# A recommender tower on one core: late tables and weights are loaded behind the first tile's turns, six tables are picked in the first round, and builds lead by fewer units

### What does this kernel compute?

```python
e = jnp.stack([tbl_f[ids[:, f]] for f in range(26)], axis=1)       # (2048, 26, 128)
sd = jnp.einsum('bfd,bd->bf', e, dense)
ss = jnp.einsum('bfd,bgd->bfg', e, e)
pairs = ss[:, iu, ju]                                              # upper triangle, k=1
z = jnp.concatenate([dense, sd, pairs], axis=1)
h = jnp.concatenate([z, dense], axis=1)                            # (2048, 607)
h = jnp.maximum(h @ W_top1 + b_top1, 0.0)                          # 512
h = jnp.maximum(h @ W_top2 + b_top2, 0.0)                          # 256
y = h @ W_top3                                                     # (2048, 1)
```

### What was edited?

In the first round six tables are picked instead of four, so three are gathered besides those that always are. SyncE now issues the loads of tables 6 to 8 and of the weights only once five groups of the first tile have been turned. The picks of the first tile are regrouped: 16, 16 and 16 parts before its gram instead of 16, 8 and 8, and 16 behind it instead of 24. Before a gram VectorE builds up to four units past the one in use (two for the second tile) instead of six; the six buffers stay. The splits of tables 6 to 8 move behind the first gram's copies on ScalarE and VectorE. In the last tile, the second layer of the tile before moves behind the gram on TensorE, and its third layer behind the last transposes on VectorE.

```diff
@@ -40,13 +40,16 @@
 TILES_IN_ALL = 16
 ROUNDS_IN_ALL = TILES_IN_ALL // 2
 
-EXTRA = [5, 0, 0, 0, 0, 0, 0, 0]
+EXTRA = [3, 0, 0, 0, 0, 0, 0, 0]
 
 
 STREAM = [(r, i, c) for r in range(ROUNDS_IN_ALL) for i in range(NP - EXTRA[r]) for c in range(PARTS_OF[i])]
 UNITS = [(r, i, h) for r in range(ROUNDS_IN_ALL) for i in range(NP - EXTRA[r]) for h in range(2)]
 UNIT_AT = {u: n for n, u in enumerate(UNITS)}
 UNIT_BUFFERS = 6
+
+
+FIRST_BUILT, SECOND_LEAD, LEAD = 7, 2, 4
 STAGES = 3
 EVEN_ROWS = 112
 COUPLES = [(r, j) for r in range(ROUNDS_IN_ALL) for j in range((NP - EXTRA[r] + 1) // 2)]
@@ -58,7 +61,7 @@
 GAP_Z, GAP_A, GAP_B, GAP_C, GAP_D, GAP_E = range(6)
 GAPS = 6
 AHEAD = 8
-BEHIND_FIRST_GRAM, BEHIND_GRAM = 24, 5
+BEHIND_FIRST_GRAM, BEHIND_GRAM = 16, 5
 ROUND_END = [sum(1 for (q, _, _) in STREAM if q <= r) for r in range(ROUNDS_IN_ALL)]
 
 
@@ -76,7 +79,7 @@
 
     behind = BEHIND_FIRST_GRAM if t == 0 else BEHIND_GRAM
     if t == 0:
-        return [16, 8, 8, 0, 0, behind]
+        return [16, 16, 16, 0, 0, behind]
     n = picks_before_gram(t) - picks_before_gram(t - 1) - (BEHIND_FIRST_GRAM if t == 1 else BEHIND_GRAM)
     n = max(n, 0)
     return [0, n // 4, n // 4, n - n // 4 * 2 - n // 7, n // 7, behind]
@@ -131,7 +134,9 @@
 
 def built_before_gram(t):
 
-    return min(units_used(t, GAP_D) + UNIT_BUFFERS, len(UNITS))
+    if t == 0:
+        return 2 * (NP - EXTRA[0]) + FIRST_BUILT
+    return min(units_used(t, GAP_D) + (SECOND_LEAD if t == 1 else LEAD), len(UNITS))
 
 
 def first_round(i):
@@ -355,8 +360,11 @@
             load_ids(3)
             load_table(5)
             load_dense(1)
+            load_ids(4)
+            load_ids(5)
+
+            sp.wait_ge(turned_full, 5)
             load_table(6)
-            load_ids(4)
             load_table(7)
             load_table(8)
             sp.dma_start(w1d2, w1_dense.rearrange("(a p) n -> p a n", a=2)).then_inc(w1d_landed, 16)
@@ -366,7 +374,7 @@
                 sp.dma_start(b1s[:, :], b1.rearrange("(c p) -> p c", p=P)).then_inc(weights_landed, 16)
             sp.dma_start(b2s[:, :], on_all(b2)).then_inc(weights_landed, 16)
             sp.dma_start(w3s[:, :], on_all(w3.rearrange("n o -> (n o)"))).then_inc(weights_landed, 16)
-            asked = 5
+            asked = 6
             for t in range(TILES):
                 if 1 < t + 1 < TILES:
                     load_dense(t + 1)
@@ -472,16 +480,15 @@
                 split_first(5)
                 keep_turned(0, 2)
                 keep_turned(0, 3)
-                split_first(6)
                 keep_ended(0, GAP_B, GAP_C)
                 for g in range(4, len(groups_of(0))):
                     keep_turned(0, g)
-                    if g == 4:
-                        split_first(7)
                 keep_ended(0, GAP_D)
                 keep_gram(act, nc.scalar.copy, 0, ACT_QUADRANTS, gram_kept_act)
+                split_first(6)
+                split_first(7)
+                pack(0)
                 split_first(8)
-                pack(0)
                 keep_held(0, GAP_E)
                 keep_pairs(0)
 
@@ -510,8 +517,10 @@
                 keep_turned(t, 0)
                 keep_turned(t, 1)
                 keep_ended(t, GAP_A, GAP_B)
+                keep_turned(t, 2)
+                keep_turned(t, 3)
                 relu_h1(t - 1)
-                for g in range(2, len(groups_of(t))):
+                for g in range(4, len(groups_of(t))):
                     keep_turned(t, g)
                 keep_gram(act, nc.scalar.copy, t, ACT_QUADRANTS, gram_kept_act)
 
@@ -599,17 +608,16 @@
                 build(2 * i)
                 build(2 * i + 1)
                 split_last(i)
-            build(2 * first_tables)
-            split_last(4)
-            build(2 * first_tables + 1)
-            build(2 * first_tables + 2)
-            split_last(5)
-            for u in range(2 * first_tables + 3, built_before_gram(0)):
+            built = 2 * first_tables
+            for u in range(built, built + 4):
                 build(u)
-            split_last(6)
             keep_blocks(0)
             fold(0)
+            split_last(6)
+            build(built + 4)
+            build(built + 5)
             split_last(7)
+            build(built + 6)
             split_last(8)
             dve.wait_ge(last_kept, NP)
             nc.vector.memset(vecs[2][:, :, VECS:SLOTS], 0.0).then_inc(zeroed, 1)
@@ -624,7 +632,6 @@
                     dve.wait_ge(weights_landed, 16 * WEIGHT_DMAS)
                 if t == LAST:
                     layer3(t - 2)
-                    layer3(t - 1)
                 keep_blocks(t)
                 if t < LAST:
                     fold(t)
@@ -636,6 +643,7 @@
             nc.vector.transpose(dots[:, 0:first, :], by_vec[:, 0:first, :]).then_inc(dots_ready, 1)
             nc.vector.transpose(dots[:, first:VECS, :], by_vec[:, first:VECS, :])
             nc.vector.transpose(dots[:, VECS:VECS + SHIFTS, :], by_vec[:, 0:SHIFTS, :]).then_inc(dots_ready, 1)
+            layer3(LAST - 1)
             layer3(LAST)
 
         @block.tensor
@@ -779,14 +787,14 @@
                 pick(t, GAP_A)
                 pick(t, GAP_B)
                 layer2(t - 2)
-                layer1(t - 1)
                 turn(t, 2)
                 turn(t, 3)
-                pe.wait_ge(z2_ready, t - 1)
-                layer2(t - 1)
+                layer1(t - 1)
                 for g in range(4, len(groups_of(t))):
                     turn(t, g)
                 grams(t)
+                pe.wait_ge(z2_ready, t - 1)
+                layer2(t - 1)
 
 
                 for m in range(M1):
```

### What does the profiler show before the change?

How to read it: one execution, slowest core, us unless ns; L and a number is a source line. 1 busy time by engine, 2 the same in 40 slices (tenths; PEclk the granted TensorE clock), 3 DMA queues, 4 the chain that set the end, 5 groups by cost and what they waited for, 6 DMA issues and landing times.

```text
span 391.4 us, 10429 instructions
## 1 busy us (share of the span) xinstructions
PE 341.7 (87%) x4190; PEld 328.0 (84%) x4190; DVE 286.7 (73%) x769; ACT 174.2 (45%) x440; POOL 271.4 (69%) x286
## 2 busy tenths in 40 slices
PE   0635689499998999999999999999999999999966
PEld 0624579499998999899999999899989999898856
DVE  3988189677888888888878878887888788835160
ACT  1244354244625445454535444355435363454542
POOL 5787777777777777777777777777777777776000
PEclk9996599699999999999999999999999999999998
DMA  5999943533244442535234433543343623222000
GB/s 141 226 238 223 231 135 82 102 72 94 68 81 89 88 81 71 103 78 101 72 78 85 93 77 78 100 83 89 76 81 82 101 66 74 52 58 55 3 2 1
DMA packets 24601, 36.31 MB, mean 93 GB/s; under 512 B 6662, under 2 KB 18310, under 8 KB 24554
## 3 DMA queue, kind: packets, MB, share of 16 engines
q1 hardware_dynamic: 15530, 17.15, 23.4%
q0 software_dynamic: 9024, 18.50, 19.3%
HBM read 35.62 MB, written 0.01 MB: 91 GB/s over the span
## 4 chain that ended last, share of the span: by engine, by line
PE 66%; DVE 17%; issue 6%; POOL 6%; DMA 3%; ACT 2%; DVEq 0%
PE picked L659 22%; DVE onehot L563 14%; PE gram L715 13%; PE pre L671 10%; PE small L682 7%; PE turned L696 7%; POOL rows L389 6%; PE pre L668 4%; DMA rows<-in_table,idx 2%; PE small L728 2%; DVE blocks L302 1%; ACT blocks L302 1%; DVE parts L550 1%; DMA idx<-in_ids 1%; DVE dots L579 1%
## 5 line engine op out<-in xcount | busy, mean ns | idle before, releaser
L389 POOL DMA_INDIRECT rows<-in_table,idx x282 | 271.2, 962 | 88.7 <-issue 77.1
L659 PE MATMUL picked<-onehot,parts 125*128 125x256 f32 x1156 | 156.4, 291 | 16.7 <-DVE parts L550 14.8
L659 PEld LDWEIGHTS picked<-onehot,parts 125*128 125x128 f32 x1156 | 145.5, 195 | 17.8 <-issue 16.5
L563 DVE TENSOR_SCALAR onehot<-idb,rowid_small 125x256 fp32r<-125x256 int32 x368 | 114.5, 380 | 28.2 <-PE picked L659 21.6
L715 PE MATMUL gram<-vecs 128*59 128x54 f32 x2048 | 66.8, 225 | 13.3 <-DVE blocks L302 9.7
L715 PEld LDWEIGHTS gram<-vecs 128*59 128x59 f32 x2048 | 62.8, 140 | 17.9 <-issue 11.7
L302 ACT COPY blocks<-gram 27x216 f32<-27x216 f32 x160 | 52.6, 329 | 48.3 <-PE gram L715 45.2
L408 ACT COPY vecs<-turned 128x512 f32<-128x512 f32 (+1 forms) x82 | 42.8, 575 | 53.9 <-PE turned L696 53.9
L563 DVE TENSOR_SCALAR onehot<-idb,rowid_large 125x256 fp32r<-125x256 int32 x210 | 65.6, 386 | 1.1 <-PE picked L659 1.1
L302 DVE COPY blocks<-gram 27x216 f32<-27x216 f32 x96 | 36.4, 385 | 40.1 <-PE gram L715 37.8
L696 PE MATMUL turned<-ident,rows 128*128 128x128 f32 x282 | 40.0, 277 | 12.5 <-DMA rows<-in_table,idx 12.5
(11 more groups left out here) (46 smaller groups left out, 117.2 us busy)
## 6 DMA issues: line engine op xcount, KB each, us to landing
idb<-in_picked_ids SPq DMA_DIRECT2D x30, 256.0 KB
rows<-in_table,idx POOLq DMA_INDIRECT x282, 2.6
vecs<-in_table SPq DMA_DIRECT2D x6, 448.0 KB
vecs<-in_table SPq DMA_DIRECT2D x3, 560.0 KB
dense_rows<-in_dense SPq DMA_DIRECT2D x16, 64.0 KB
idb<-in_picked_ids SPq DMA_DIRECT2D x7, 128.0 KB
w1p<-in_w_pairs SPq DMA_DIRECT2D x1, 702.0 KB
late<-in_w_dense SPq DMA_DIRECT2D x1, 512.0 KB, 11.3
```

What stands on the lines that cost most here:

```text
L389: pool.indirect_dma_start(rows[:, n % ROW_BUFFERS, :], None, tables[f], bass.IndirectOffsetOnAxis(ap=idx[:, t, f:f + 1], axis=0),).then_in ...
L563: last = nc.vector.tensor_scalar(onehot[u % UNIT_BUFFERS][:, c, :], idb[n % IDS_BUFFERS][0:ROWS_PER_PART, i % 2, :], rowid[i][:, at:at + 1 ...
L659: last = nc.tensor.matmul(dst, parts[i][:, c, a, :], onehot[u % UNIT_BUFFERS][:, c % half, :], start=(c == 0 and a == 0), stop=(c == PARTS ...
```

### How fast was the old version?

| | before |
|---|---|
| median of 3 runs | 391.65 us (388.86 to 391.85) |
| profiled execution, its time | 393.52 us |
| its span | 391.4 us |
| TensorE (PE) busy | 341.7 us (87%) |
| VectorE (DVE) busy | 286.7 us (73%) |
| GpSimd (POOL) busy | 271.4 us (69%) |
| ScalarE (ACT) busy | 174.2 us (45%) |
| mean granted TensorE clock | 0.965 |

### What did the forecast say?

The prediction took TensorE to bound the kernel once it runs steadily, with the first 80 us set by loads and VectorE. Terms: 391.7 - 11 - 2.5 + 2 - 0.3 = 380 us, range 374 to 387 with 8 chances in 10.

### Did it help?

Run time went down by 3.0%.

| | before | after |
|---|---|---|
| median | 391.16 us (4 runs, 388.86 to 391.85) | 378.81 us (4 runs, 377.59 to 382.12) |
| ratio | | 0.9699, 95% interval 0.9649 to 0.975 |
| profiled execution, its span | 393.52, 391.4 us | 379.16, 377.2 us |
| mean granted TensorE clock | 0.965 | 0.991 |

The change made the kernel faster by 12.35 us. The forecast was 380 us, with a range of 374 to 387. The profiled execution of before is 2.4 us above its median and that of after 0.4 us above, so the spans differ by 14.2 us, more than the medians.

What follows compares the result with a forecast made beforehand.

Steps and rivals of the forecast that it cites:

- The first gram would come at 38 us: Tile 0: with loads held back gathers land earlier, six tables set the gram; start near 38 us instead of 43.6.
- The second gram would end at 66 us, 11 us earlier: Tile 1: VectorE builds 32 columns instead of 49, saving 5.3 us; the gram ends at 66 us, not 77.1.
- The 5.2 us stall: Halfway through the second gram: VectorE builds for 15.3 us without a break before emptying it, stalling it 5.2 us.
- 2.5 us gained in the middle: Shorter lead removes some of the other 4.5 us that grams wait for VectorE's copies: 2.5 us gained.
- 2 us lost to missing units: Tile 2: VectorE enters with five units fewer in hand and picks wait for it: 2 us lost.
- 0.3 us gained in the last tile: End: last second layer fills 2.2 us of TensorE idling, but the gram waits for ScalarE's relus: 0.3 us gained.
- The feared case: Tiles 1 and 2: held 3.6 MB delays splits, TensorE starves at a lower clock, 396 us; slower by over 1%: 0.06.

### Why was the prediction right in its time and only partly in its reasons?

**The main cause.** The kernel went from 391.16 to 378.81 us mainly by two parts that need each other: shorter leads of VectorE's builds, and six picked tables in the first round instead of four. The shorter leads, made alone in the old kernel, brought it from 391.04 us (the median beside these runs) to 386.56 us; six tables, made alone, to 387.25 us. In the changed kernel, going back to four tables costs 7.2 us and going back to a lead of six from the third tile on costs 4.9 us. The sum of the two made alone is 8.3 us of 12.35 (6.7 by the ratios). Why they bring more together is seen in the traces: with the leads alone TensorE came to tile 2's gathered rows 4.15 us before they were there, and with six tables, which take four gathers of 1.25 us out of the first round, no row was waited for there; with six tables alone the second gram still stalled for 3.60 us, and with the leads it did not. Moving the later splits behind the first gram belongs with them: it let that gram start at 36.9 instead of 39.7 us with six tables and unheld loads (those two kernels differ in their leads too, so this size rests on ScalarE's rows, where a split of table 7 stood ahead of the last copy). The moved splits and the regrouped picks were not put back alone, so how the last 4 us divide between them, the new order of the last tile and the joint effect stays open.

**The first gram would come at 38 us since the held loads let the gathers land: the time right, the reason not the one at work.** It came at 37.3 us. But with the loads put back it came at 36.9 us and the gram of tile 14 at 342.4 against 342.3 us, so the hold gained nothing that shows before the last gram. The mechanism exists: with four tables in the first round the hold brought the first gram from 41.1 to 36.3 us, though the whole kernel took 2.2 us longer. With six tables, two rows fewer to gather in tile 0 were enough, and nothing was left for the hold to bring. The Trainium skill, "DMA: Bandwidth & Descriptors", section "Queues, rings and completion order", says that a DMA engine takes packets in turn from the queues that have work. That fits rows which come slowly but steadily beside the loads: of the kernel with unheld loads, gathers issued from 20 to 36 us landed after 7.9 us (median of those whose landing the trace tells), those of 60 to 90 us after 2.6 us.

**The second gram would end at 66 us, 11 us earlier: right in kind, 2.1 us too much.** It ended at 68.2 us, 8.9 us earlier. The forecast added 5.6 us of an earlier first gram and 5.3 us of columns that VectorE no longer builds. It did not see that the splits of the three held tables, now interleaved with three builds behind the first gram, make ScalarE and then the turned groups wait: 5.01 us of TensorE's time at 50 to 55 us. This happens with the loads put back too, and VectorE has no idle time there, so it is VectorE's order and not the landing of the tables. Nor did it count TensorE's clock: before the change the wait of 4.30 us for rows was followed by a first gram at a granted clock of 0.60 (5.78 us, now 4.12), and the stall of 5.23 us by half a gram at 0.50 (3.45 us, now about 2.0). That is 3.1 of the 8.9 us. Up to 2.8 us more can be chance in the profile of before: with the new leads alone, which change nothing ahead of it, the first gram started at 40.85 instead of 43.61 us.

**The 5.2 us stall came from the lead: shown, with a limit.** The new leads alone took it away whole, and the second gram's end went from 77.09 to 68.77 us. But in the changed kernel, a second-tile lead of six brings back only 1.21 us, of which 0.26 us is left at tile 14. VectorE builds 52 columns between the two grams' copies there, more than the 49 before the change, but 12 of them stand between the splits, ahead of TensorE's wait of 5.01 us, and the last 40 begin at 54.7 us where the 49 began at 57.4. So it is not the count of columns alone that stalls the gram, but when the last of them is done against the gram's first half.

**2.5 us gained in the middle and 2 us lost to missing units: the gain under-rated, the loss over-rated.** From the second gram's end to tile 14's gram the stretch shrank from 276.9 to 274.1 us. VectorE's parting of the grams fell from 9.7 to 0.2 us (5.2 of it the second gram's, so 4.3 in this stretch), and only one wait of 1.4 us for a unit appeared. The rest of the 2 us was read from a count of units, with no row behind it.

**0.3 us gained in the last tile: too small.** The way from the gram of tile 14 to the last took 19.30 us in the old order and 18.42 in the new, 0.9 us. The forecast let ScalarE's relus hold up the gram, and they do, but the gram's wait for ScalarE only grew from 0.47 to 1.28 us, while the second layer that left had taken 1.89 us there.

**The feared case, loads that land too late and starve TensorE through tiles 1 and 2, did not come with six tables.** With four tables and the held loads a part of it did: 6.5 us of waits for rows from 50 to 90 us. The forecast had the danger but not what kept it away, fewer rows to gather.

**The sum.** 11 + 2.5 - 2 + 0.3 made 11.8 us; the medians gave 12.35. Read off the profiles, the terms missed by -2.1, +2.3 (2.8 where 0.5 net stood) and +0.6 us and made up for each other, so it was in part luck, and the good time proves less of the reasoning than it seems. The profiles' 14.2 us have more of clock in them than that: 1.6 us behind the last gram and 3.1 us in the first two.

### What carries over to other kernels?

How far a producer runs ahead is a cost as well as a cushion: where the same engine also empties the consumer's buffers, units built ahead of need stand in front of that copy, and a shorter lead is free as long as the trace shows the next use later than the build. Ask of each gain which engine is met next: shorter leads paid in full only once the gather engine, for whose rows nothing waited behind the first gram in the trace before, had fewer rows to fetch. Count with a stall what follows it: here TensorE's granted clock was 0.50 to 0.60 behind the long ones, and the next matmuls took up to 1.7 us longer. Do not credit a gain to the part of a change that was meant to bring it; here the kernel with the held loads put back had every mark up to the last gram within 0.5 us of the changed one.

### What did the runs show of the hardware that was not expected?

GpSimd issues one gather of 128 rows every 1.25 us (0.94 busy and 0.30 between; a few in the first 60 us took up to 2.3 us), so the 17 of one tile take 21.25 us, and a tile in the middle takes 21.33 us (from 108.25 to 129.58 us after the change). GpSimd is counted as 71% busy and yet has no room: in the middle TensorE is full and the gathers are within 0.1 us of setting the pace as well. Further work saved on TensorE alone there should bring little; this was not tried.

Two windows of about 2 us behind the last gram, in the kernel with unheld loads, against one in the kernel after (the columns are us, busy time of each engine, PEclk, DMA share, GB/s):

```profile
370.90:372.90 2.00, 2.00 (x12) 2.00 (x11) 0.00 (x0) 0.37 (x1) 0.00 (x0) 0.50 0.00 0
372.90:374.90 2.00, 2.00 (x12) 1.92 (x12) 0.00 (x0) 1.10 (x3) 0.00 (x0) 0.71 0.00 0
```

```profile
371.20:373.20 2.00, 2.00 (x18) 1.92 (x17) 0.00 (x0) 1.47 (x4) 0.00 (x0) 1.00 0.00 0
```

The same part of the program ran there at 0.50 of the clock (1.2 GHz) in one profile and at full clock (2.4 GHz) in the other, after TensorE had waited twice, about 0.5 and 1.0 us, in both. The stretch from the last gram's start to the end took 18.1 us or 16.5 us by that. This 1.6 us is of the size of several effects studied here, and medians that differ by 2 us say little here without the marks in the traces. The Trainium skill, "TensorE: Matmul & The Clock Gate", Part 1, describes just these two levels, the lower one after idle time; the traces agree on the levels (0.50 and 1.00), and show that like waits were followed by either.
